# Finish stage of a vision tower: the down product as float32r parts with the weights stationary, taken a step later and turned back by transposes

## The chip, the cores and the metric

One core of a Trainium2 chip runs the whole program. The metric is the device time of the program in microseconds, as the median of several executions. The profile is of one execution.

## The reference, cut to what matters

The program is a two-layer tower over 64 images of 196 patches and a class token (197 tokens of 128 features). The change lies in the last block, the feed-forward part of layer 1, with eight experts of which each token uses two, and a shared expert:

```python
x_flat = x.reshape(n, d)                         # d = 128
shared_out = silu(x_flat @ shared_gate) * (x_flat @ shared_up) @ shared_down
probs = softmax(x_flat @ router)
topk_scores, topk_idx = top_k(probs, 2)          # combine: (n, 8), zero but for the two chosen
gate = silu(einsum('nd,edh->enh', x_flat, W_gate))   # 8 experts of 64 columns
up = einsum('nd,edh->enh', x_flat, W_up)
y = einsum('enh,ehd->end', gate * up, W_down)
out = x + shared_out + einsum('ne,end->nd', combine, y)
```

Ahead of it in the same stage stand the end of the layer-1 mixer (`u * mixed @ Wo + bo + shortcut`) and the layer norm whose result is `x_flat`. All of it is float32.

## The kernel before

The function `finish` does this last block for 198 token rows of 64 images in 33 units (`NU1`) of six tokens (`TU`), so 384 columns (`COL`) in a unit, as three tiles (`NT`) of 128 rows. Each engine runs its own list of work step by step, and semaphores `filled[...]` and `read[...]` tie them: TensorE fills a PSUM bank and counts `filled`, the engine that empties it counts `read`, and `take` lets TensorE into a bank only when its last user has been read. The banks go round in the order of the list `order`, eight banks for 24 names, one of them `spare`. An engine does its list strictly in order.

In step n the front part works on unit n (the `Wo` product `proj`, sum and statistics, rstd on GpSimd, normalised rows `xn` on ScalarE, their transposes `normT`, router), the back part works on unit n-1 (gate and up products, combine weights, down product), and the lead part prepares unit n+1 (transposes `xsT` of its rows, `u` product, transposes `mixT` of the mixer values).

Float32 products are made in two ways. Where the operand is split into a high and a low float32r part (`wide`, `u`), three matmuls of 384 columns (high by high, high by low, low by high) give one product with the weights stationary. Elsewhere (`proj`, `down`, router) the matmul is plain float32 with the data stationary, in pieces of 128 columns, each of which the trace shows as two instructions.

TensorE's list in a step is: `gate0 up0 gate1 up1`, `proj`, `gate2 up2`, `combT` (the combine weights turned), `sh` (shared gate and up together), `gate3 up3`, `bc0` to `bc3` (the weights spread over the hidden rows by a selection matrix, L2022), `xsT`, then the down product: the shared part (L2034) and `down(0)`, `down(1)`, then `normT`, `down(2)`, router, `down(3)` (all L1996), then `u` and `mixT`. For the down product the hidden rows `gu` are the stationary operand, so the result comes out with tokens on the partitions, and VectorE adds it straight to `h3` at the end of the step (L2218); SyncE then stores the unit.

ScalarE's list in a step is: two silus of `u` (L2081), `gate(0)` to `gate(2)` (L2074), the `combT` copy, the silu of the shared gate (L2091), `gate(3)`, three normalising activations `xn` (L2098), the copy of `xsT`, the copy of `normT` to `xnT` (L2104) that the router waits for, and the cast of `xnT` to its high part (L2108).

VectorE's list is: `mixed(0)`, `mixed(1)` (L2127, which `proj` waits for), `up(0)`, the combine weights (they wait for GpSimd's exponential `lexp`, L1974), `up(1)`, the sum into `h3` and its statistics (aggregate L2195), `up(2)`, `shared()` (L2139, which waits for the silu of the shared gate), `up(3)`, four multiplications by `bc` (L2204), the low part of `xsT`, the low part of `xnT`, the choice of experts (L2161 to L2174), the final addition.

GpSimd's list is: rstd and shift, the copy of the next mixer values, a bias addition, `lexp`.

The weight parts for `wide` and `pick` are made from raw loads by VectorE in the stage before, `values_and_mix` (L1754 is one of these operations).

Of the kernel before, what the change touches and what calls it, by code (L numbers as in the profile page):

```python
# [1070 lines left out]
def layer1_weights(m):  # L1071
    return {
        "wv": m.sb("l1_wv", [D, 2 * D]), "bv": m.sb("l1_bv", [TP, 2 * D]), "wu": m.sb("l1_wu", [D, 2 * D]),
        "bo": m.sb("l1_bo", [D, D]), "bu": m.sb("l1_bu", [D, 2]), "wo": m.sb("l1_wo", [D, 2, D]),
        "router": m.sb("l1_router", [D, E1]), 
        "down": m.sb("l1_down", [D, NC1, D]),
        "sdown": m.sb("l1_sdown", [D, D]),
        "expid": m.sb("expert_ids", [D, E1]), "in": m.sem("l1_w_in"),
    }


def layer1_parts(m):
    return {
        "wide": m.sb("l1_wide", [D, 2, 2 * (E1 + 1) * F1], F32R), "pick": m.sb("l1_pick", [D, NC1, D], F32R), "wup": m.sb("l1_wu_parts", [D, 2, 2 * D], F32R),
    }
# [504 lines left out]
def load_layer1(sp, t, w):  # L1590
# [9 lines left out]
        (w["down"][:, :, :], t["L1_ffn_W_down"].rearrange("(i a) h d -> (a h) i d", a=2)),  # L1600
        (w["sdown"][F1:D, :], t["L1_ffn_shared_down"]),
# [4 lines left out]
    assert len(pairs) == 11  # L1606


def values_and_mix(nc, t, keep, w, mixer, vx):

    with ExitStack() as ctx:
# [5 lines left out]
        raw = l.sb("l1_wide_raw", [D, 2 * (E1 + 1) * F1])  # L1617
        pick_in, raw_in = l.sem("v_pick_in"), l.sem("l1_wide_in")
# [11 lines left out]
        with nc.Block() as block:  # L1630

            @block.sync
            def _(sp):
# [10 lines left out]
                sp.dma_start(pick[:, :, :], t["pick"]).then_inc(pick_in, 16)  # L1644
                for it in range(1, B // (2 * nb)):
# [13 lines left out]
            def _(pe):  # L1659
# [29 lines left out]
                pe.wait_ge(w_in, 16 * 11)  # L1689
# [38 lines left out]
            def _(v):  # L1728
                v.sem_inc(prer, nb)
                v.sem_inc(outd, 2)  # L1730
                v.wait_ge(w_in, 16 * 11)
# [24 lines left out]
                v.wait_ge(pick_in, 16)  # L1756
# [4 lines left out]
                with v.Fori(3, B // (2 * nb) - 1) as it:  # L1761
# [5 lines left out]
            def _(act):  # L1767
                act.sem_inc(vr, nb)
                act.sem_inc(outa, 2)
                act.wait_ge(w_in, 16 * 11)  # L1770
# [26 lines left out]
def finish(nc, t, keep, w, mixer, front):  # L1797
# [7 lines left out]
    order = ["gate0", "up0", "gate1", "up1", "proj", "gate2", "up2", "combT", "sh", "gate3", "up3", "bc0", "bc1", "bc2", "bc3", "xsT", "down",  # L1805
             "normT", "router", "u0", "u1", "mixT0", "mixT1", "spare"]
    count = {"xsT": 1, "gate": NC1, "up": NC1, "sh": 1, "u": 2, "mixT": 2, "proj": 1, "combT": 1, "bc": NC1, "normT": 1, "down": 1, "router": 1}
    ahead = {"xsT": 1, "u": 1, "mixT": 1, "proj": 0, "normT": 0, "router": 0, "gate": -1, "up": -1, "sh": -1, "combT": -1, "bc": -1, "down": -1}
    nb = 8
    NS = len(order)  # L1810
    with ExitStack() as ctx:
# [6 lines left out]
        y = l.sb("f_y", [D, 2, COL])  # L1818
# [5 lines left out]
        gu = l.sb("f_hidden", [D, NC1 + 1, COL])  # L1824
# [24 lines left out]
        mvr, veps, rsr, xnr, expr_, cbr = (l.sem(n) for n in ("f_meanvar_ready", "f_vareps_ready", "f_rstd_ready", "f_xn_ready", "f_lexp_ready", "f_split_ready"))  # L1849
        dc, dm, dheld, stored = l.sem("f_comb_steps"), l.sem("f_mask_steps"), l.sem("f_dve_held"), [l.sem(f"f_stored{i}") for i in range(3)]  # L1850
        xhr, xpr, lsr = l.sem("f_high_parts_ready"), l.sem("f_xn_parts_ready"), l.sem("f_lsub_ready")
        sts, shg = l.sem("f_stats_ready"), l.sem("f_shared_gate_ready")
# [8 lines left out]
        def take(pe, n, s):  # L1861

            i = order.index(s) - nb
            while True:
                back = i // NS
                name, k = parts(order[i % NS])
                if name != "spare":
                    unit = n + back + ahead[name]
                    if not isinstance(n, int) or 0 <= unit < NU1:
                        pe.wait_ge(read[name], count[name] * unit + k + 1)  # L1870
                        return
                    if n + back < -1:
                        return
# [7 lines left out]
        def each_step(eng, step):  # L1881
# [8 lines left out]
            step(NU1, NU1 % 3, NU1 // 3, False, False, True)  # L1890

        assert NU1 % 3 == 0

        with nc.Block() as block:

            @block.sync
            def _(sp):
# [9 lines left out]
                def store(n, par):  # L1907

                    wait(sp, read, n, "down")
# [8 lines left out]
                def step(n, par, half, lead, front, backs):  # L1918
# [6 lines left out]
                    if backs:  # L1925
                        store(n - 1, (par + 2) % 3)
# [6 lines left out]
                for n in range(NU1 - 4, NU1 + 1):  # L1933
# [5 lines left out]
            def _(pool):  # L1939
# [7 lines left out]
                pool.wait_ge(cst, 5)  # L1947
# [10 lines left out]

# [328 lines left out]
```

## Time and profile before

| what | value |
|---|---|
| median of 3 runs | 1464.04 us (1462.13 to 1464.86) |
| profiled execution, its own time | 1463.87 us |
| its span from first to last instruction | 1462.0 us |
| TensorE busy | 1335.1 us, 91% of the span |
| VectorE busy | 1036.2 us, 71% |
| ScalarE busy | 868.6 us, 59% |
| GpSimd busy | 564.5 us, 39% |
| mean granted TensorE clock | 0.962 |

Busy time is a mean over stages with different limits. The `finish` stage covers about the last 490 us.

### The profile page before, as it was taken

To read this page: it belongs to the slowest core of one execution; us is meant where nothing else is said; L and a number is where in the kernel's file an instruction comes from. 1 tells how busy PE (TensorE), PEld (TensorE's weight loads), DVE (VectorE), ACT (ScalarE), POOL (GpSimd) and SP (SyncE) were. 2 spreads that over 40 slices of the span, in tenths; PEclk is the share of its full clock that TensorE was granted. 3 is DMA by queue.
4 is the path that set the end of the run, shared out by engine and by line. 5 is a ranking of instruction groups with operands and counts; after the bars stand their busy time and mean duration, and the time that the engine had idled before them with its cause. 6 is when DMAs were issued, how large, how long until landed. Compare 5 with 4: busy or idle time off the path is not lost. (4 is left out here: it accounts for less than half of the span.)

```text
span 1462.0 us, 29356 instructions
## 1 busy us (share of the span) xinstructions
PE 1335.1 (91%) x8974; PEld 1154.7 (79%) x8974; DVE 1036.2 (71%) x3968; ACT 868.6 (59%) x2015; POOL 564.5 (39%) x684
## 2 busy tenths in 40 slices
PE   0989999999979998999997799969999999999998
PEld 0978999999766676666665577759999999999997
DVE  0566788889868888777775673227777777777776
ACT  1656877787655776877777794114444444444443
POOL 1122322233332554544645000015555555555553
PEclk9999999999779999999998899999999999999999
DMA  4422363313125044232322545740111111111110
GB/s 163 171 102 96 106 189 125 139 46 103 46 61 166 24 123 120 88 85 79 102 67 71 141 122 162 241 150 20 48 39 42 48 32 48 36 45 40 40 38 16
DMA packets 171413, 130.91 MB, mean 90 GB/s; under 512 B 10325, under 2 KB 166276, under 8 KB 168628
## 3 DMA queue, kind: packets, MB, share of 16 engines
q1 hardware_dynamic: 171316, 129.70, 29.7%
q8 instruction: 50, 0.82, 0.2%
q14 instruction: 47, 0.39, 0.1%
HBM read 96.87 MB, written 32.81 MB: 89 GB/s over the span
## 5 line engine op out<-in xcount | busy, mean ns | idle before, releaser
L1986 PE MATMUL ps_f<-f_xnT_parts,l_wide 128*128 128x384 f32 x891 | 180.9, 347 | 1.6 <-DVE f_h L2218 1.6
L1974 POOL TENSOR_TENSOR f_lexp<-f_consts,f_lsub 128x24 f32<-128x24 f32 x33 | 137.9, 4178 | 86.9 <-DVE f_lsub L2164 86.9
L1986 PEld LDWEIGHTS ps_f<-f_xnT_parts,l_wide 128*128 128x128 f32 x891 | 152.3, 190 | 4.8 <-issue 1.8
L1239 POOL TENSOR_TENSOR expert_rows_parts<-expert_rows,expert_rows_parts 98x512 fp32r<-98x512 f32 x64 | 82.8, 1294 | 157.6 <-ACT expert_rows_parts L1423 156.3
L2074 ACT ACTIVATE f_gate<-ps_f 128x384 f32<-128x384 f32 x132 | 65.0, 492 | 109.4 <-PE ps_f L1986 108.3
L591 PE MATMUL ps_tokens<-pixelsT,patch_wT 112*128 112x224 f32 (+1 forms) x560 | 118.3, 358 | 1.3 <-ACT pixelsT L749 1.1
L1996 PE MATMUL ps_f<-l_down,f_hidden 128*128 128x128 f32 x792 | 110.2, 283 | 0.0
L591 PEld LDWEIGHTS ps_tokens<-pixelsT,patch_wT 112*128 112x128 f32 (+1 forms) x560 | 102.2, 191 | 3.2 <-ACT pixelsT L749 1.3
L1283 PE MATMUL ps_e_ring<-expert_hidden,e_w 128*128 128x392 f32 x256 | 95.9, 498 | 6.2 <-ACT expert_hidden L1400 6.2
L1996 PEld LDWEIGHTS ps_f<-l_down,f_hidden 128*128 128x128 f32 x792 | 96.0, 192 | 4.1 <-DVE f_hidden L2204 0.2
L1276 PE MATMUL ps_e_hidden<-expert_in,e_w 128*128 128x392 f32 x256 | 96.7, 506 | 1.0 <-DVE expert_in L1500 1.0
L1300 PE MATMUL ps_e_ring<-expert_rows_parts,onehot 98*99 98x256 f32 x512 | 77.9, 298 | 19.9 <-issue 12.4
L1400 ACT ACTIVATE expert_hidden<-ps_e_hidden,e_bias_cols 128x392 f32<-128x392 f32 x128 | 67.9, 584 | 47.0 <-PE ps_e_hidden L1276 47.0
L1300 PEld LDWEIGHTS ps_e_ring<-expert_rows_parts,onehot 98*99 98x99 f32 x512 | 68.1, 175 | 26.0 <-issue 16.0
L1283 PEld LDWEIGHTS ps_e_ring<-expert_hidden,e_w 128*128 128x128 f32 x256 | 46.9, 189 | 47.7 <-issue 20.0
L1707 PE MATMUL ps_v<-toeplitz,mixer_values 99*64 99x198 f32 (+1 forms) x1024 | 76.1, 295 | 6.7 <-ACT mixer_values L1779 1.9
L514 POOL TENSOR_TENSOR ln_var_eps<-ln_meanvar,ln_eps 99x4 f32<-99x4 f32 x64 | 13.1, 205 | 174.3 <-DVE ln_meanvar L910 174.3
L1418 ACT ACTIVATE expert_rows<-ps_e_ring,slot_gate 98x128 f32<-98x128 f32 x256 | 72.9, 366 | 11.7 <-PE ps_e_ring L1291 10.1
L2135 DVE TENSOR_TENSOR f_hidden<-ps_f,f_gate 128x384 f32<-128x384 f32 x132 | 72.7, 550 | 8.5 <-PE ps_f L1986 3.0
L1276 PEld LDWEIGHTS ps_e_hidden<-expert_in,e_w 128*128 128x128 f32 x256 | 49.9, 198 | 36.4 <-issue 4.4
L578 PE MATMUL ps_pixelsT<-ident,pixels_cut 112*112 112x112 f32 (+1 forms) x560 | 67.2, 270 | 12.1 <-POOL attn_weights L502 7.6
L1707 PEld LDWEIGHTS ps_v<-toeplitz,mixer_values 99*64 99x64 f32 x1024 | 59.9, 136 | 23.1 <-DMA toeplitz<-scratch_apad 14.5
(235 smaller groups left out, 3444.3 us busy)
## 6 DMA issues: line engine op xcount, KB each, us to landing
pixels<-in_x SPq DMA_DIRECT2D x24, 1200.5 KB
toeplitz<-scratch_apad SPq DMA_DIRECT2D x128, 153.1 KB
wanted_tokens<-scratch_slots SPq DMA_DIRECT2D x16, 606.4 KB
scratch_h<-front_rows SPq DMA_DIRECT2D x8, 792.0 KB
scratch_xn<-xn SPq DMA_DIRECT2D x8, 792.0 KB
xn_rows<-scratch_xn SPq DMA_DIRECT2D x8, 792.0 KB
h_rows<-scratch_h SPq DMA_DIRECT2D x8, 792.0 KB
front_rows<-scratch_xs SPq DMA_DIRECT2D x16, 396.0 KB
```

Source lines behind the costliest of these rows:

```text
L591: x = nc.tensor.matmul(pO[:, 0:2 * ROWS], wT[0:n * PX, c, :], xT[0:n * PX, u % 2, c, :], start=c == 0, stop=c == len(CH) - 1)
L1239: nc.gpsimd.tensor_tensor(vp[:, b % 2, :, 1, :], vr_[:, b % 2, :, :], vp[:, b % 2, :, 0, :].bitcast(F32), ALU.subtract).then_inc(vlr, 1)
L1276: x = nc.tensor.matmul(hid[2 * (e % 2) + c][:, 0:GI * KTOP], w1[:, e, c * D:(c + 1) * D], ex[:, e, :, :].rearrange("p b k -> p (b k)"), st ...
L1283: x = nc.tensor.matmul(slot(f"out{e}")[:, 0:GI * KTOP], w2[:, e, c, :], hm[:, e % 2, c, :], start=c == 0, stop=c == 1)
L1300: x = nc.tensor.matmul(slot(f"spread{b}")[0:TP, q * 2 * D:(q + 1) * 2 * D], hot[:, b, j, q * TP:(q + 1) * TP], vp[:, b % 2, j, :, :].rearr ...
L1400: x = nc.scalar.activation(hm[:, e % 2, c, :], hid[2 * (e % 2) + c][:, 0:GI * KTOP], ACT.Gelu, bias=bcol[:, c, e:e + 1])
L1418: x = nc.scalar.activation(vr_[:, b % 2, j, :], slot(f"rows{b}")[0:SLOT2, j * D:(j + 1) * D], ACT.Copy, scale=slot_gate[:, bass.ds(c, 1)])
L1707: x = nc.tensor.matmul(o, mixer[0:TP, u * CPU + k, (2 * q + h) * B:(2 * q + h + 1) * B], toep[:, r, h, k, 0:SP - q * TP], start=q == 0, st ...
L1974: nc.gpsimd.tensor_tensor(lexp[:, :, :].rearrange("p j e -> p (j e)"), cons[:, 2, :], lsub[:, :, :].rearrange("p j e -> p (j e)"), ALU.pow ...
L1986: x = nc.tensor.matmul(psum(s)[:, 0:COL], w["wide"][:, a, c], xnp[:, b, :], start=p == 0, stop=p == 2)
L1996: x = nc.tensor.matmul(psum("down")[:, j * D:(j + 1) * D], gu[:, i, j * D:(j + 1) * D], w["down"][:, i, :], start=False, stop=i == NC1 - 1 ...
L2135: nc.vector.tensor_tensor(gu[:, i, :], psum(f"up{i}")[:, 0:COL], gs[:, i, :], ALU.mult).then_inc(read["up"], 1)
```

## The change

The down product is made like the wide ones: `w["downp"]` holds a high and a low float32r part of the down weights (four blocks of 128 hidden rows, and the shared down weights as a fifth block whose upper half is zero), `gup` the two parts of the hidden rows, and 15 matmuls of 384 columns give the result with features on the partitions. This happens one step later than before (unit n-2 in step n), between `gate2 up2` and `combT`. ScalarE copies the result out of PSUM into `xn`, TensorE turns it back by three transposes (`back`) between `sh` and `gate3`, and VectorE adds that to `h3` between `shared()` and `up(3)`. The split of the hidden rows is shared out: ScalarE casts the high parts (blocks 0 and 1 after the `xn` activations, blocks 2 to 4 at the end of its step), GpSimd subtracts for the low part of blocks 0 and 1 (`gate_low`, ahead of `lexp`), VectorE for blocks 2 to 4 (1152 columns, at the end of its step). The hidden rows and the mixed values are now written in place (`gs`, `us`; `gu` and `y` are gone). One more step is added behind the last one. The parts of the down weights are made by VectorE in `values_and_mix`, and their two loads move there.

```diff
-    order = ["gate0", "up0", "gate1", "up1", "proj", "gate2", "up2", "combT", "sh", "gate3", "up3", "bc0", "bc1", "bc2", "bc3", "xsT", "down",
-             "normT", "router", "u0", "u1", "mixT0", "mixT1", "spare"]
+    order = ["gate0", "up0", "gate1", "up1", "proj", "gate2", "up2", "down", "combT", "sh", "back", "gate3", "up3", "bc0", "bc1", "bc2", "bc3",
+             "xsT", "normT", "router", "u0", "u1", "mixT0", "mixT1"]
...
 # values_and_mix, VectorE
+                nc.vector.memset(draw[0:F1, NC1, :], 0.0).then_inc(high, 1)
+                images(3, True)
+                v.wait_ge(high, 3)
+                nc.vector.tensor_copy(w["downp"][:, 1, :, :], draw[:, :, :]).then_inc(high, 1)
+                images(4, True)
+                v.wait_ge(high, 4)
+                nc.vector.tensor_tensor(w["downp"][:, 0, :, :], draw[:, :, :], w["downp"][:, 1, :, :].bitcast(F32), ALU.subtract)
...
 # each_step
+            step(NU1 + 1, (NU1 + 1) % 3, (NU1 + 1) // 3, False, False, False)
+        def late(n):
+            return not isinstance(n, int) or n >= 2
...
 # SyncE
-                    if backs:
-                        store(n - 1, (par + 2) % 3)
+                    if late(n):
+                        store(n - 2, (par + 1) % 3)
...
 # GpSimd
+                def gate_low(u):
+                    pool.wait_ge(ghr, 3 * u + 2)
+                    nc.gpsimd.tensor_tensor(gup[:, 0, 0:2, :], gs[:, 0:2, :], gup[:, 1, 0:2, :].bitcast(F32), ALU.subtract).then_inc(glp, 1)
...
                         bias((par + 1) % 3, half + (par + 1) // 3)
-                    pool.wait_ge(lsr, n + 1)
+                    if backs:
+                        gate_low(n - 1)
+                    pool.wait_ge(dm, 5 * n + 2)
...
 # TensorE
                     if backs:
                         gate_up(2)
+                    if late(n):
+                        take(pe, n, "down")
+                        pe.wait_ge(glp, n - 1)
+                        pe.wait_ge(gld, n - 1)
+                        for i in range(NC1 + 1):
+                            for p, (a, b) in enumerate(((1, 1), (1, 0), (0, 1))):
+                                x = nc.tensor.matmul(psum("down")[:, 0:COL], w["downp"][:, a, i, :], gup[:, b, i, :], start=i == 0 and p == 0, stop=i == NC1 and p == 2)
+                        x.then_inc(filled["down"], 1)
...
                         wide("sh", 2 * NC1 * D)
+                    if late(n):
+                        take(pe, n, "back")
+                        wait(pe, read, n - 2, "down")
+                        for j in range(NT):
+                            x = nc.tensor.transpose(psum("back")[:, j * D:(j + 1) * D], xn[:, j, :], ident[:, :])
+                        x.then_inc(filled["back"], 1)
...
-                    if backs:
-                        take(pe, n, "down")
-                        wait(pe, read, n - 1, "sh")
-                        for j in range(NT):
-                            nc.tensor.matmul(psum("down")[:, j * D:(j + 1) * D], gu[F1:D, NC1, j * D:(j + 1) * D], w["sdown"][F1:D, :], start=j == 0, stop=False, skip_group_check=True)
-                        down(0)
-                        down(1)
...
-                    if backs:
-                        down(2)
...
-                    if backs:
-                        down(3).then_inc(filled["down"], 1)
...
 # ScalarE
+                        if late(n):
+                            act.wait_ge(glp, n - 1)
                         gate(0)
                         gate(1)
+                        if late(n):
+                            act.wait_ge(gld, n - 1)
                         gate(2)
+                    if late(n):
+                        wait(act, filled, n - 2, "down")
+                        nc.scalar.copy(xn[:, :, :].rearrange("p j d -> p (j d)"), psum("down")[:, 0:COL]).then_inc(read["down"], 1)
...
                         for j in range(NT):
                             nc.scalar.activation(xn[:, j, :], h3[:, par, j, :], ACT.Identity, bias=shift[:, j:j + 1], scale=rstd[:, j:j + 1]).then_inc(xnr, 1)
+                    if backs:
+                        wait(act, read, n - 1, "bc1")
+                        nc.scalar.copy(gup[:, 1, 0:2, :], gs[:, 0:2, :]).then_inc(ghr, 1)
...
                         nc.scalar.copy(xnp[:, 1, :], xnT[:, :]).then_inc(xhr, 1)
+                    if backs:
+                        wait(act, read, n - 1, "bc3")
+                        nc.scalar.copy(gup[:, 1, 2:, :], gs[:, 2:, :]).then_inc(ghr, 1)
...
 # VectorE
                         shared()
+                    if late(n):
+                        wait(v, filled, n - 2, "back")
+                        a = h3[:, (par + 1) % 3, :, :].rearrange("p j d -> p (j d)")
+                        nc.vector.tensor_tensor(a, psum("back")[:, 0:COL], a, ALU.add).then_inc(read["back"], 1)
+                    if backs:
                         up(3)
...
                         choose()
                     if backs:
-                        wait(v, filled, u, "down")
-                        p = (par + 2) % 3
-                        a = h3[:, p, :, :].rearrange("p j d -> p (j d)")
-                        nc.vector.tensor_tensor(a, psum("down")[:, 0:COL], a, ALU.add).then_inc(read["down"], 1)
+                        v.wait_ge(ghr, 3 * u + 3)
+                        wait(v, read, u, "sh")
+                        nc.vector.tensor_tensor(gup[:, 0, 2:, :], gs[:, 2:, :], gup[:, 1, 2:, :].bitcast(F32), ALU.subtract).then_inc(gld, 1)
```

## Rows read from the trace of the kernel before

**Rows 1.** Busy time by stretch: us, PE, PEld, DVE, ACT, POOL, granted clock, DMA share, GB/s

```profile
1004.72:1444.38 439.66, 439.66 (x3100) 419.42 (x3099) 342.46 (x1302) 206.45 (x433) 248.16 (x215) 1.00 0.17 40
```

**Rows 2.** Timeline of TensorE over one step: start us, us, what

```profile
1203.40 0.91 PE L1996 MATMUL ps_f<-l_down,f_hidden 128*128 128x128 f32 x6
1204.07 1.30 PE L2058 MATMUL ps_f<-f_xsT_parts,l_wu_parts 128*128 128x384 f32 x6
...
1205.94 2.32 PE L1986 MATMUL ps_f<-f_xnT_parts,l_wide 128*128 128x384 f32 x12
1208.10 1.50 PE L2008 MATMUL ps_f<-l_wo,f_y 128*128 128x128 f32 x12
1209.35 1.29 PE L1986 MATMUL ps_f<-f_xnT_parts,l_wide 128*128 128x384 f32 x6
1210.48 0.49 PE L2015 MATMUL ps_f<-ident,f_split 128*128 128x128 f32 x3
1210.72 1.81 PE L1986 MATMUL ps_f<-f_xnT_parts,l_wide 128*128 128x384 f32 x9
1212.37 0.86 PE L2022 MATMUL ps_f<-f_combT,l_pick 128*128 128x384 f32 x4
...
1213.49 0.93 PE L2034 MATMUL ps_f<-l_sdown,f_hidden 64*128 64x128 f32 x6
...
1215.79 0.49 PE L2041 MATMUL ps_f<-ident,f_xn 128*128 128x128 f32 x3
1216.12 0.83 PE L1996 MATMUL ps_f<-l_down,f_hidden 128*128 128x128 f32 x6
1216.94 0.81 PE L2049 MATMUL ps_f<-l_router,f_xnT 128*128 128x8 f32 x6
1217.60 0.91 PE L1996 MATMUL ps_f<-l_down,f_hidden 128*128 128x128 f32 x6
```

**Rows 3.** Timeline of VectorE over the same step

```profile
1203.71 0.32 DVE L2161 MAX8 f_top<-ps_f 128x8 f32<-128x8 f32 x3
...
1204.90 0.21 DVE L2172 TENSOR_TENSOR f_eq<-expert_ids,f_top_f 128x48 f32<-128x48 f32 x1
...
1205.24 0.55 DVE L2218 TENSOR_TENSOR f_h<-ps_f,f_h 128x384 f32<-128x384 f32 x1
1206.03 1.15 DVE L2127 TENSOR_TENSOR f_y<-ps_f,f_u 128x192 f32<-128x192 f32 x4 [0.23 <-PE ps_f L2064]
...
1211.46 0.32 DVE L2195 BATCH_NORM_AGGREGATE f_meanvar<-f_stats 128x2 f32<-128x6 f32 x3 [0.16 <-DVE f_stats L2190]
...
1213.43 1.95 DVE L2204 TENSOR_TENSOR f_hidden<-f_hidden,ps_f 128x384 f32<-128x384 f32 x4
```

**Rows 4.** Timeline of ScalarE over the same step

```profile
1210.16 0.49 ACT L2074 ACTIVATE f_gate<-ps_f 128x384 f32<-128x384 f32 x1 [1.89 <-PE ps_f L1986]
...
1216.32 0.48 ACT L2104 COPY f_xnT<-ps_f 128x384 f32<-128x384 f32 x1 [1.24 <-PE ps_f L2041]
1216.83 0.51 ACT L2108 CAST f_xnT_parts<-f_xnT 128x384 fp32r<-128x384 f32 x1
```

**Rows 5.** Timeline of GpSimd over the same step

```profile
1204.32 4.18 POOL L1974 TENSOR_TENSOR f_lexp<-f_consts,f_lsub 128x24 f32<-128x24 f32 x1 [2.62 <-DVE f_lsub L2164]
```

**Rows 6.** Groups by line and shape: xcount | busy us, mean ns | idle before, releaser

```profile
L1239 POOL TENSOR_TENSOR expert_rows_parts<-expert_rows,expert_rows_parts 98x512 fp32r<-98x512 f32 x64 | 82.8, 1294 | 157.6 <-ACT expert_rows_parts L1423 156.3
...
L169 ACT CAST xn_parts<-xn_rows 99x512 fp32r<-99x512 f32 x32 | 19.5, 617 | 6.2 <-DMA xn_rows<-scratch_xn 3.1 <-DVE expert_in L1500 3.1
...
L1754 DVE TENSOR_TENSOR l_wide<-l_wide_raw,l_wide 128x1152 fp32r<-128x1152 f32 x1 | 1.3, 1347 | 0.0
```

**Rows 7.** Busy time and granted clock of three short stretches

```profile
1445.30:1446.90 1.60, 0.00 (x0) 0.01 (x1) 1.37 (x9) 0.00 (x0) 1.60 (x1) 1.00 0.00 0
1447.20:1450.70 3.50, 3.50 (x13) 3.50 (x12) 1.49 (x7) 0.98 (x2) 2.26 (x1) 0.52 0.30 56
886.50:889.00 2.50, 0.62 (x4) 0.17 (x2) 0.92 (x2) 2.40 (x3) 0.00 (x0) 1.00 0.02 7
```

More of the change, by code:

```diff
@@ L1730, in _ @@
                 v.sem_inc(outd, 2)
[L1731 removed]
+                v.wait_ge(w_in, 16 * 9)
                 def bias(it, b):
@@ L1797, in finish @@
 def finish(nc, t, keep, w, mixer, front):
-    order = ["gate0", "up0", "gate1", "up1", "proj", "gate2", "up2", "combT", "sh", "gate3", "up3", "bc0", "bc1", "bc2", "bc3", "xsT", "down",
-             "normT", "router", "u0", "u1", "mixT0", "mixT1", "spare"]
-    count = {"xsT": 1, "gate": NC1, "up": NC1, "sh": 1, "u": 2, "mixT": 2, "proj": 1, "combT": 1, "bc": NC1, "normT": 1, "down": 1, "router": 1}
-    ahead = {"xsT": 1, "u": 1, "mixT": 1, "proj": 0, "normT": 0, "router": 0, "gate": -1, "up": -1, "sh": -1, "combT": -1, "bc": -1, "down": -1}
+    order = ["gate0", "up0", "gate1", "up1", "proj", "gate2", "up2", "down", "combT", "sh", "back", "gate3", "up3", "bc0", "bc1", "bc2", "bc3",
+             "xsT", "normT", "router", "u0", "u1", "mixT0", "mixT1"]
+    count = {"xsT": 1, "gate": NC1, "up": NC1, "sh": 1, "u": 2, "mixT": 2, "proj": 1, "combT": 1, "bc": NC1, "normT": 1, "down": 1, "back": 1, "router": 1}
+    ahead = {"xsT": 1, "u": 1, "mixT": 1, "proj": 0, "normT": 0, "router": 0, "gate": -1, "up": -1, "sh": -1, "combT": -1, "bc": -1, "down": -2, "back": -2}
     nb = 8
@@ L1866, in take @@
                 name, k = parts(order[i % NS])
[L1867 to L1873, printed above, removed]
+                unit = n + back + ahead[name]
+                if not isinstance(n, int) or 0 <= unit < NU1:
+                    pe.wait_ge(read[name], count[name] * unit + k + 1)
+                    return
+                if n + back < -1:
+                    return
                 i -= nb
@@ L1907, in store @@
                 def store(n, par):
-                    wait(sp, read, n, "down")
+                    wait(sp, read, n, "back")
                     for r in range(2):
@@ L1932, in _ @@
                         step(3 * it + r + 2, (r + 2) % 3, it + (r + 2) // 3, True, True, True)
-                for n in range(NU1 - 4, NU1 + 1):
+                for n in range(NU1 - 4, NU1 + 2):
                     step(n, n % 3, n // 3, n < NU1 - 1, n < NU1, True)
@@ L1991, in gate_up @@
                         wide(f"up{i}", (NC1 + i) * D)
-                    def down(i):
-                        wait(pe, read, n - 1, f"bc{i}")
-                        for j in range(NT):
-                            x = nc.tensor.matmul(psum("down")[:, j * D:(j + 1) * D], gu[:, i, j * D:(j + 1) * D], w["down"][:, i, :], start=False, stop=i == NC1 - 1, skip_group_check=True)
-                        return x
                     if backs:
@@ L2077, in step @@
                         if not (isinstance(n, int) and n == 0):
-                            wait(act, read, n - 1, "mixT1")
+                            wait(act, filled, n - 1, "proj")
                         for h in range(2):
@@ L2132, in up @@
                         wait(v, read, u, f"gate{i}")
-                        if i == 0 and not (isinstance(n, int) and n < 2):
-                            wait(v, filled, u - 1, "down")
-                        nc.vector.tensor_tensor(gu[:, i, :], psum(f"up{i}")[:, 0:COL], gs[:, i, :], ALU.mult).then_inc(read["up"], 1)
+                        nc.vector.tensor_tensor(gs[:, i, :], psum(f"up{i}")[:, 0:COL], gs[:, i, :], ALU.mult).then_inc(read["up"], 1)
                     def shared():
-                        v.wait_ge(shg, u + 1)
```

93 lines of the change are left out of this document (49 added, 44 removed).

## The prediction

> **What bounds the kernel now.** I read the stage first by stretch: over 439.66 us, which are 31 steps of the finish stage, TensorE is busy for all 439.66 us at full granted clock [rows 1]. A step is 439.66 / 31 = 14.18 us, and none of the other engines is busy for more than 78% of it. Next comes the timeline of TensorE over one step [rows 2]: each start follows the one before with nothing between, so the differences of starts are what each piece costs. They are, from 1203.40: last piece of the down product 0.67, u and mixT together 1.87, four wide products 2.16, proj 1.25, gate2 and up2 1.13, combT 0.24, sh with gate3 and up3 1.65, bc and xsT 1.12, the shared and the first two down pieces 2.30, normT 0.33, third down piece 0.82, router 0.66. The sum is 14.20. Last come the timelines of the three other engines over that step [rows 3 to 5], to see how far each is from being late. They matter more than the shares of busy time: each engine takes its list in order, so a late item delays all behind it.
>
> Below, R is the time at which TensorE ends the router (1203.40 in the step shown), and all times count from it.
>
> **What TensorE gains.** Removed are 0.67 + 2.30 + 0.82 = 3.79 us. The 15 new matmuls have the shape of the wide ones, nine of which start and are through in 1212.37 - 1210.72 = 1.65 us, so 0.183 each and 2.75 together; the three transposes cost 0.24 to 0.33 [rows 2], and I take 0.33. TensorE's own work per step becomes 14.20 - 3.79 + 3.08 = 13.49, a gain of 0.7. The Trainium skill speaks for this part: "Perfetto Trace Analysis", section Optimizing Tensor Performance, says that larger matmuls are more efficient than smaller ones where they are possible. By that rule alone the step would shrink, which is the rival on the faster side below.
>
> **The new cycle.** One step is followed round, from R to the next R, with each engine's list in its new order.
>
> VectorE starts choosing experts at R + 0.31 and is ready for the next item at 1205.24, R + 1.84 [rows 3]. That item was an addition of 0.55; now it is the subtraction over 1152 columns, whose exact shape took 1.35 us once in the trace [rows 6]. Consecutive operations overlap a little (four of 0.55 take 1.95 [rows 3], so 0.47 each), so mixed() starts at about R + 3.15 instead of R + 2.63 and lasts 1.15 [rows 3], to R + 4.30. From an end on one engine to the start on TensorE pass about 0.14 (ScalarE's copy ends at 1216.80 and the router starts at 1216.94 [rows 2, 4]). TensorE could start proj at 1.87 + 2.16 = R + 4.03; it starts at R + 4.45, and ends at 5.70.
>
> Then gate2 and up2 to 6.83, the down product to 9.58, combT to 9.82, sh (a third of the nine, 0.55) to 10.37. ScalarE starts about 0.26 after a product is through (a gate product ends at 1209.35 + 0.55, its silu starts at 1210.16 [rows 2, 4]) and its items of 384 columns follow each other at 0.51 [rows 4]. Ahead of the shared silu stand in its list the new copy of the down result (9.84 to 10.32) and the combT copy (from 10.35), so the silu runs from 10.88 to 11.36. VectorE's shared() waits for it. Before, its statistics ended at 1211.46 + 0.32, R + 8.4 [rows 3], and nothing there changes, since the exponential ends at 1208.50 [rows 5], R + 5.1, and holds the combine weights as before; so VectorE stands for 2.5 us between up(2), done at 8.9, and shared() at 11.40. Then follow back's addition at 11.9, up(3) at 12.4, the bc multiplications from 13.0 at 0.47 each: bc1 is done at 14.0. TensorE's back waits for ScalarE's copy until 10.46, 0.1 late, and holds nobody.
>
> Now the new wait that I take for decisive. ScalarE's cast of blocks 0 and 1 waits for bc1, and behind it are queued the xsT copy and the xnT copy, for which the router waits. A cast of 384 columns takes 0.51 [rows 4] and one of 512 takes 0.617 [rows 6], so 768 take 0.83 and 1152 about 1.15. The cast runs 14.05 to 14.88, the xsT copy from 14.8, the xnT copy from 15.25 to 15.73, the router starts at 15.87 and ends at 16.53. normT itself is done by 13.8 (xn comes from ScalarE behind gate3, from 12.1 to 13.3). TensorE idles some 2.1 us between normT and the router, where 0.82 was covered by the third down piece.
>
> The state at 16.53 is the assumed one: the low part of xnT ends at about R + 0.4 so that choosing starts at R + 0.35, ScalarE's second cast is over at R + 0.85, before VectorE asks for it and before the u silu. The step is therefore 16.53, an addition of 2.35 us. GpSimd subtracts 768 columns in 1.9 (512 take 1.294 [rows 6]), from 14.95 to 16.9, and lsub comes at 17.4: covered, with 0.5 to spare; if it took 2.6 it would only delay lexp, which has slack now.
>
> Thirty steps (n from 2 to 31) are of this kind: +70.5 us. If each of the some ten links is 0.03 off in one direction the sum moves by 9 us; an error of 0.5 us in a step moves it by 15.
>
> **The ends and the stage before.** After bc3 of the last unit came down and the addition. Now come a cast 1.15, the subtraction 1.35, 2.75 of matmuls, a copy, three transposes and an addition with three handovers (about 2.1): 7.35 against 1.8 for what it replaces, the overlap of the list taken off: +5; the step before it has the down product of unit 31 in it, +3. Together +8, between +5 and +12. In the stage before, VectorE gets a copy and a subtraction of 640 columns; between nothing and the 1.35 of the operation with 1152 [rows 6] for each, I take +1.5. The store follows the addition at 12.4 and its buffer is rewritten only at 16.53 + 6.7 = 23.2, so nothing. Moved loads: nothing, they are issued first in their stage and asked for only after three rounds of images.
>
> **The clock.** Behind 1.60 us without a matmul the clock fell to 0.52 for about 3.5 us [rows 7]: 13 matmuls in 3.5 us instead of 19, 1.1 us lost. In another place 1.88 us (2.50 less 0.62) without one changed nothing [rows 7]. The new step has a gap of 2.1 us with only transposes before it and the small router products behind it, so I expect a fall in about half of the steps, and, since 0.42 of it lies in the wait for proj, about 1 us for each: 15 x 1 = +15 between 0 and +35.
>
> **Sum.** 1463.87 + 70.5 + 8 + 1.5 + 15 = 1559 against the profiled execution's own time, which is within 0.2 of the median of 1464.04. Forecast 1558 us.
>
> **Rivals.**
> (1) The clock never falls. Then 1544. For it speaks the stretch at 886.50; against it the one at 1445.30. With a fall in every step: 1580 to 1590, by the same price.
> (2) VectorE and GpSimd block each other. The subtraction over 1152 columns reads two SBUF operands while GpSimd's lexp runs. If it could start only when lexp ends (R + 5.1), proj would move by 5.1 - 1.9 = 3.2 us more in every step: +96, 1640. Against it: the equality operation at 1204.90 reads two SBUF operands too and takes 0.21 inside lexp's 4.18 [rows 3, 5]. The Trainium skill, "SBUF — State Buffer", section Who interferes with whom, has a VectorE instruction with two SBUF inputs and a GpSimd instruction that reads SBUF exclude each other for a whole instruction; by that rule the equality would have waited till 1208.50, and this trace doesn't show it.
> (3) Faster: the cycle does not close. If ScalarE's cast is not what holds xnT, and normT's copy is hidden, TensorE stays the bound at 13.49: 30 x (-0.69) + 9.5 = -11, 1453. It decides from a cycle shorter than 13.87 (9.5 / 30 below 14.18). For it: three engines each have idle time in the step. Against it: the copy between normT and router (1215.79 to 1216.94, 1.15) has no cover left whatever else happens, so even here 14.3 and 1477 is more natural.
> (4) The chain is partly loose, because one of the links (the silu behind two copies, the cast behind bc1) overlaps better than I think: a step of 14.3 to 15.4, 1477 to 1520.
>
> **Chances.** Forecast with some falls 0.50, (1) 0.20 with the clock full and 0.08 with falls throughout, (2) 0.04, (3) 0.06, (4) 0.12. The range that holds eight in ten runs from 1525 to 1598. A measurement of this kernel tells differences of over about 0.2% (3 us) from none: faster 0.06, within it 0.03, slower 0.91.
>
> **What would show it.** In the changed trace: a step of about 16.5 us (17 with falls) from router to router; TensorE idle some 2 us before the router, released by ScalarE's copy L2104's successor, and 0.4 before proj; VectorE idle 2.5 us before the shared multiplication, released by ScalarE's silu; ScalarE's first cast released by VectorE's bc multiplication; 15 matmuls in 2.75 us; stretches of clock 0.5 behind the gap. Wrong would be a cast that starts long before bc1 would allow, or a router that starts 0.8 after normT's last transpose, as it does now.

## Result and the profile after

The changed kernel takes 1571.35 us (median of 4 runs, 1567.61 to 1574.87), the kernel before on the same chip 1464.45 us. The ratio is 1.0729, with an interval of 1.0709 to 1.0748: slower. The profiled execution took 1571.89 us at a span of 1570.1, against 1463.87 and 1462.0 before.

The busy time by stretch of the kernel after (columns as in [rows 1]) holds 30 steps of finish, two stretches within one step, and what follows the 30 steps, from the last u product on. The two lines below it are the same thirty steps and what follows them in the kernel before.

```profile
1008.76:1526.54 517.78, 454.73 (x2641) 436.61 (x2642) 384.75 (x1291) 263.18 (x511) 298.16 (x241) 0.89 0.14 33
1250.34:1255.84 5.50, 5.50 (x27) 5.41 (x26) 5.09 (x20) 2.78 (x5) 4.51 (x2) 0.69 0.19 54
1256.00:1264.00 8.00, 8.00 (x56) 7.84 (x54) 4.94 (x18) 3.10 (x9) 3.94 (x6) 1.00 0.00 0
1526.54:1570.10 43.56, 30.98 (x157) 29.07 (x156) 24.19 (x75) 14.97 (x27) 13.69 (x9) 0.82 0.07 13
```

```profile
1005.39:1431.17 425.78, 425.78 (x3003) 406.25 (x3002) 331.96 (x1261) 200.20 (x420) 242.58 (x210) 1.00 0.17 41
1431.17:1462.00 30.83, 25.39 (x164) 23.93 (x162) 18.33 (x68) 9.18 (x19) 9.75 (x6) 0.93 0.10 19
```

Thirty steps take 517.78 us, 17.26 each on average (28 take 17.1 to 17.3, two take 18.4); the same thirty took 425.78 before. That is 92.0 of the 108.1 us by which the span grew. Another 12.7 come after the thirty steps (43.56 against 30.83), and 3.4 lie ahead of them (1008.76 against 1005.39). TensorE, which was busy for all of its time in these steps [rows 1], is now busy for 454.73 of 517.78, and its granted clock is 0.89 instead of 1.00. Within a step the clock is 0.69 in the 5.5 us behind the router (second line) and 1.00 in the 8 us in the middle (third).

The timeline of TensorE over one step after (compare [rows 2]; the brackets give idle time and what ended it):

```profile
1246.89 0.68 PE L2064 MATMUL ps_f<-ident,f_xn 128*128 128x128 f32 x3
1249.68 0.81 PE L2069 MATMUL ps_f<-l_router,f_xnT 128*128 128x8 f32 x6 [2.11 <-ACT f_xnT L2133]
1250.34 2.00 PE L2076 MATMUL ps_f<-f_xsT_parts,l_wu_parts 128*128 128x384 f32 x6
1252.14 1.49 PE L2082 MATMUL ps_f<-ident,f_mixed 128*128 128x128 f32 x6
1253.28 2.72 PE L2006 MATMUL ps_f<-f_xnT_parts,l_wide 128*128 128x384 f32 x12
1255.84 1.50 PE L2022 MATMUL ps_f<-l_wo,f_u 128*128 128x128 f32 x12
1257.10 1.29 PE L2006 MATMUL ps_f<-f_xnT_parts,l_wide 128*128 128x384 f32 x6
1258.22 2.77 PE L2032 MATMUL ps_f<-f_gate_parts,l_down_parts 128*128 128x384 f32 x15
1260.83 0.49 PE L2038 MATMUL ps_f<-ident,f_split 128*128 128x128 f32 x3
...
1266.86 0.81 PE L2069 MATMUL ps_f<-l_router,f_xnT 128*128 128x8 f32 x6 [2.09 <-ACT f_xnT L2133]
```

Between normT (L2064) and the router (L2069) TensorE now stands for 2.1 us, and ScalarE's copy of normT ends that wait. The timeline of ScalarE (compare [rows 4]) shows why the copy is late:

```profile
1261.91 0.48 ACT L2115 ACTIVATE f_gate<-ps_f 64x384 f32<-64x384 f32 x1
...
1263.13 1.26 ACT L2124 ACTIVATE f_xn<-f_h,f_shift,f_rstd 128x128 f32<-128x128 f32 x3
1265.13 0.83 ACT L2127 CAST f_gate_parts<-f_gate 128x768 fp32r<-128x768 f32 x1 [0.74 <-DVE f_gate L2239]
1265.86 0.47 ACT L2130 CAST f_xsT_parts<-ps_f 128x384 fp32r<-128x384 f32 x1
1266.23 0.48 ACT L2133 COPY f_xnT<-ps_f 128x384 f32<-128x384 f32 x1
```

The copy at 1266.23 stands behind the xsT cast, and both stand behind the new cast of gate blocks, which waits for VectorE's bc multiplication (L2239). The timeline of VectorE (compare [rows 3]) shows that this multiplication is late because the shared one (L2169) waited 2.73 us for ScalarE's silu, which waits for a product made behind the 15 new matmuls:

```profile
1250.12 0.97 DVE L2247 TENSOR_TENSOR f_xnT_parts<-f_xnT,f_xnT_parts 128x384 fp32r<-128x384 f32 x1 [0.30 <-ACT f_xnT_parts L2137]
1251.01 0.30 DVE L2191 MAX8 f_top<-ps_f 128x8 f32<-128x8 f32 x3
...
1252.19 0.21 DVE L2202 TENSOR_TENSOR f_eq<-expert_ids,f_top_f 128x48 f32<-128x48 f32 x1
...
1252.60 1.36 DVE L2252 TENSOR_TENSOR f_gate_parts<-f_gate,f_gate_parts 128x1152 fp32r<-128x1152 f32 x1
1253.87 1.14 DVE L2159 TENSOR_TENSOR f_u<-ps_f,f_u 128x192 f32<-128x192 f32 x4
...
1262.42 0.56 DVE L2169 TENSOR_TENSOR f_gate<-ps_f,f_gate 64x384 f32<-64x384 f32 x1 [2.73 <-ACT f_gate L2115]
...
1264.07 1.95 DVE L2239 TENSOR_TENSOR f_gate<-f_gate,ps_f 128x384 f32<-128x384 f32 x4
```

The waits of the whole stretch (us in total, times, longest) say that it is so in each of the 30 steps:

```profile
DVE f_gate L2169 <- ACT f_gate L2115: 82.2, 30, 2.8
PE ps_f L2069 <- ACT f_xnT L2133: 63.1, 30, 2.1
ACT f_gate_parts L2127 <- DVE f_gate L2239: 22.4, 30, 0.8
```

GpSimd's two items behind the cast (compare [rows 5]) are its new subtraction and lexp:

```profile
1248.86 1.82 POOL L1973 TENSOR_TENSOR f_gate_parts<-f_gate,f_gate_parts 128x768 fp32r<-128x768 f32 x1 [2.66 <-ACT f_gate_parts L2127]
1251.61 4.18 POOL L1994 TENSOR_TENSOR f_lexp<-f_consts,f_lsub 128x24 f32<-128x24 f32 x1 [0.94 <-DVE f_lsub L2194]
```

### The profile page after: what moved, and what is told of

It is laid out like the page before. It is cut to its first block and busy times, and to the rows that moved or that the text cites. A ratio compares the mean times of both kernels' runs of the same rounds, so it can differ in the third digit from the quotient of the medians.

```text
span 1570.1 us, 28970 instructions
## 1 busy us (share of the span) xinstructions
PE 1374.3 (88%) x8578; PEld 1192.3 (76%) x8578; DVE 1095.1 (70%) x4004; ACT 938.8 (60%) x2114; POOL 624.7 (40%) x718
## 5 line engine op out<-in xcount | busy, mean ns | idle before, releaser
L2006 PE MATMUL ps_f<-f_xnT_parts,l_wide 128*128 128x384 f32 x891 | 209.4, 378 | 1.0 <-DVE f_xnT_parts L2247 1.0
L2006 PEld LDWEIGHTS ps_f<-f_xnT_parts,l_wide 128*128 128x128 f32 x891 | 172.3, 215 | 1.1 <-DVE f_xnT_parts L2247 1.1
L2032 PE MATMUL ps_f<-f_gate_parts,l_down_parts 128*128 128x384 f32 x495 | 93.4, 340 | 5.3 <-DVE f_gate_parts L2252 5.3
L1973 POOL TENSOR_TENSOR f_gate_parts<-f_gate,f_gate_parts 128x768 fp32r<-128x768 f32 x33 | 59.9, 1814 | 92.1 <-ACT f_gate_parts L2127 92.1
L1299 PE MATMUL ps_e_ring<-expert_rows_parts,onehot 98*99 98x256 f32 x512 | 77.0, 295 | 21.0 <-issue 13.7
L2032 PEld LDWEIGHTS ps_f<-f_gate_parts,l_down_parts 128*128 128x128 f32 x495 | 88.3, 192 | 5.6 <-issue 5.6
L2069 PE MATMUL ps_f<-l_router,f_xnT 128*128 128x8 f32 x198 | 29.2, 268 | 66.6 <-ACT f_xnT L2133 66.6
L1299 PEld LDWEIGHTS ps_e_ring<-expert_rows_parts,onehot 98*99 98x99 f32 x512 | 67.1, 172 | 26.7 <-issue 17.1
L2069 PEld LDWEIGHTS ps_f<-l_router,f_xnT 128*128 128x128 f32 x198 | 27.1, 207 | 72.0 <-issue 71.2
```

Of the source, the lines that this page charges most:

```text
L1299: x = nc.tensor.matmul(slot(f"spread{b}")[0:TP, q * 2 * D:(q + 1) * 2 * D], hot[:, b, j, q * TP:(q + 1) * TP], vp[:, b % 2, j, :, :].rearr ...
L2006: x = nc.tensor.matmul(psum(s)[:, 0:COL], w["wide"][:, a, c], xnp[:, b, :], start=p == 0, stop=p == 2)
L2032: x = nc.tensor.matmul(psum("down")[:, 0:COL], w["downp"][:, a, i, :], gup[:, b, i, :], start=i == 0 and p == 0, stop=i == NC1 and p == 2)
L2069: x = nc.tensor.matmul(psum("router")[:, j * E1:(j + 1) * E1], xnT[:, j * D:(j + 1) * D], w["router"][:, :], start=True, stop=True)
```

## Experiments

The theory: the cycle of the prediction, that is the chain of waits from one router to the next, made longer by a falling clock. Its rivals: VectorE and GpSimd hold each other; or the work of the split itself is what costs, wherever it stands. Edits are against the changed kernel unless said otherwise.

**1. Fill the gap before the router**, to price the clock alone. The fillers are matmuls whose result nobody reads: they write the router's PSUM tile, which the router then starts anew.

```diff
 take(pe, n, "router")
+if late(n):
+    for _ in range(11):
+        nc.tensor.matmul(psum("router")[:, 0:COL], w["wide"][:, 1, 0:D], w["wide"][:, 1, D:D + COL], start=True, stop=True)
```

> The changed kernel with 11 matmuls of 384 columns more per step, made between normT and the router into the router's bank, where TensorE now stands for 2.1 us waiting for ScalarE's copy of normT; their result is overwritten. Theory A (the clock falls behind that gap and makes u, mixT and the four wide products take 5.5 us where 4.0 is their price at full clock): the fillers take 2.0 us, fit into the gap, the clock stays full, and the step falls from 17.17 us to about 16.5, where VectorE's subtraction and the mixed values are the bound ahead of proj: 1571 - 30 x 0.65 = about 1551 us. Theory B (the clock does not matter, or follows something else): no change within 3 us. Theory C (the fillers are in the way of the router): slower by up to 0.2 us a step, 1577.

Measured: 1545.95 us, ratio to the kernel before 1.0564 (1.0526 to 1.0601; so too in the ratios below). The busy time by stretch and the timeline of TensorE in it:

```profile
1003.07:1500.27 497.20, 472.37 (x2971) 441.90 (x2972) 382.61 (x1291) 260.41 (x511) 299.06 (x241) 1.00 0.14 34
```

```profile
1248.92 2.17 PE L2069 MATMUL ps_f<-l_wide 128*128 128x384 f32 x11
1251.18 0.84 PE L2072 MATMUL ps_f<-l_router,f_xnT 128*128 128x8 f32 x6
1251.87 1.30 PE L2079 MATMUL ps_f<-f_xsT_parts,l_wu_parts 128*128 128x384 f32 x6
...
1256.68 1.60 PE L2022 MATMUL ps_f<-l_wo,f_u 128*128 128x128 f32 x12 [0.76 <-DVE f_u L2162]
```

At a full clock a step is 497.20 / 30 = 16.57 us. The clock had cost 517.78 - 497.20 = 20.6 us, 0.69 a step. It costs no more because the slow stretch hid another wait: u takes 1.30 instead of 2.00, but now TensorE waits 0.76 for VectorE ahead of proj. The rest of the longer step is the cycle through the other engines, not TensorE's own work.

**2. ScalarE's cast of blocks 0 and 1 moved behind the two xnT items**, to test the queue at the router.

```diff
-if backs:
-    wait(act, read, n - 1, "bc1")
-    nc.scalar.copy(gup[:, 1, 0:2, :], gs[:, 0:2, :]).then_inc(ghr, 1)
 ... (xsT cast, xnT copy, xnT cast)
+if backs:
+    wait(act, read, n - 1, "bc1")
+    nc.scalar.copy(gup[:, 1, 0:2, :], gs[:, 0:2, :]).then_inc(ghr, 1)
```

> The changed kernel with ScalarE's cast of the hidden blocks 0 and 1 moved behind the xnT copy and the xnT cast in its list. Theory A (the cast, waiting for VectorE's bc1, holds the copy for which the router waits): the router starts 1.4 us earlier after proj's end, the gap before it shrinks to about 0.7 us, the clock stays full, mixed and proj come at their full-clock times; GpSimd's subtraction and so lexp come 1.5 us later, which is just hidden. Step about 14.8 us, 1571 - 30 x 2.4 = 1500 us; if the clock still falls in every step 1530. Theory B (the down product standing ahead of sh and gate3 on TensorE is what holds everything, the cast only shares its delay): a step of 16.5 or more, 1551 or more.

Measured: 1526.84 us, ratio 1.0417 (1.0377 to 1.0458). From its stretch of 30 steps, and from the timelines of its TensorE, VectorE and GpSimd:

```profile
1006.95:1484.62 477.67, 435.72 (x2642) 410.85 (x2641) 377.97 (x1291) 259.17 (x512) 303.45 (x240) 0.95 0.15 36
```

```profile
1244.61 0.81 PE L2069 MATMUL ps_f<-l_router,f_xnT 128*128 128x8 f32 x6 [0.66 <-ACT f_xnT L2130]
1245.73 1.46 PE L2076 MATMUL ps_f<-f_xsT_parts,l_wu_parts 128*128 128x384 f32 x6 [0.32 <-DVE f_xsT_parts L2243]
```

```profile
1247.25 0.65 DVE L2202 TENSOR_TENSOR f_eq<-expert_ids,f_top_f 128x48 f32<-128x48 f32 x1
```

```profile
1245.82 2.02 POOL L1973 TENSOR_TENSOR f_gate_parts<-f_gate,f_gate_parts 128x768 fp32r<-128x768 f32 x1 [2.48 <-ACT f_gate_parts L2137]
```

The gap before the router fell from 2.11 to 0.66, and 40 us of the thirty steps went (517.78 less 477.67). That is less than the 1500 us expected at a full clock, and close to the 1530 for a clock that still falls: a new wait of 0.32 for the xsT part appeared, and the clock is 0.95. The moved cast also moved GpSimd's subtraction, into the choosing of experts: the equality there takes 0.65 instead of 0.21, as it starts while the subtraction runs.

**3. No split of the gate products**: both casts and both subtractions left out, so the down product is made of constant parts (set to zero once, at the start) and the result lacks it. All matmuls remain; the waits for the parts, not shown here, go with the split.

```diff
-    nc.scalar.copy(gup[:, 1, 0:2, :], gs[:, 0:2, :]).then_inc(ghr, 1)      # ScalarE
 ...
-    nc.scalar.copy(gup[:, 1, 2:, :], gs[:, 2:, :]).then_inc(ghr, 1)
 ...
-    gate_low(n - 1)                                                         # GpSimd
 ...
-    nc.vector.tensor_tensor(gup[:, 0, 2:, :], gs[:, 2:, :], gup[:, 1, 2:, :].bitcast(F32), ALU.subtract)
```

> The changed kernel without the split of the hidden rows: both casts on ScalarE and both subtractions (GpSimd, VectorE) are left out, the parts hold zeros from the start, and the 15 matmuls, the copy, the three transposes and the addition stay. It leaves the down product out of the result. Theory A (the split's places in the lists are what costs, and what stays is TensorE's own order with an uncovered copy between normT and the router): step 14.2 to 14.4 us, about 1482 us, still not below the kernel before, because 0.8 us stand open ahead of the router. Theory B (wide down product gains its 0.7 us once the split is gone): step 13.5, about 1458 us.

Measured: 1505.99 us, ratio 1.0285 (1.0251 to 1.032). Its thirty steps, and the start of u in three that follow each other:

```profile
1004.99:1468.86 463.87, 434.53 (x2642) 414.05 (x2642) 331.49 (x1261) 209.10 (x450) 243.78 (x210) 0.94 0.15 37
```

```profile
1068.22 1.32 PE L2073 MATMUL ps_f<-f_xsT_parts,l_wu_parts 128*128 128x384 f32 x6 [0.32 <-DVE f_xsT_parts L2230]
...
1082.83 1.54 PE L2073 MATMUL ps_f<-f_xsT_parts,l_wu_parts 128*128 128x384 f32 x6 [0.32 <-DVE f_xsT_parts L2230]
...
1099.03 1.32 PE L2073 MATMUL ps_f<-f_xsT_parts,l_wu_parts 128*128 128x384 f32 x6 [0.32 <-DVE f_xsT_parts L2230]
```

This is above what I expected by 24 us: its steps take 14.6 and 16.2 us nearly by turns (16 of the 30 are long), and the clock is 0.94, although the gap before the router is only 0.66 here. That gap, and the 0.32 behind the router, are the same in short and long steps.

**4. GpSimd's subtraction replaced by a memset of the same tile**, which reads nothing; the low part of blocks 0 and 1 is therefore missing from the result. `hold` waits for the same semaphore. This is the test of engines that hold each other.

```diff
-    pool.wait_ge(ghr, 3 * u + 2)
-    nc.gpsimd.tensor_tensor(gup[:, 0, 0:2, :], gs[:, 0:2, :], gup[:, 1, 0:2, :].bitcast(F32), ALU.subtract).then_inc(glp, 1)
+    hold(pool, ghr, 3 * u + 2, held)
+    nc.gpsimd.memset(gup[:, 0, 0:2, :].bitcast(F32), 0.0).then_inc(glp, 1)
```

> The changed kernel with GpSimd's subtraction of blocks 0 and 1 replaced by a memset of the same tile, which reads nothing; it leaves the low part of these two blocks out. In the changed kernel VectorE's subtraction of xnT took 0.97 us where it took 0.56 before, and it ended as GpSimd's subtraction did. Theory A (VectorE with two SBUF inputs is held while GpSimd reads SBUF): 0.56 us again, choosing starts 0.35 us earlier, but the step hardly shortens (by 0 to 0.2 us, 0 to 6 us in all), since TensorE at low clock is what holds proj. Theory B (it is a wait for something else): 0.97 us as now.

Measured: 1565.78 us (2 runs), ratio 1.0689 (1.0644 to 1.0734). VectorE's timeline in it, and its thirty steps:

```profile
1243.81 0.56 DVE L2247 TENSOR_TENSOR f_xnT_parts<-f_xnT,f_xnT_parts 128x384 fp32r<-128x384 f32 x1 [0.29 <-ACT f_xnT_parts L2137]
```

```profile
1002.27:1520.13 517.86, 454.72 (x2642) 436.35 (x2642) 376.94 (x1291) 263.13 (x511) 265.45 (x240) 0.89 0.14 33
```

The xnT subtraction takes 0.56 instead of 0.97: it had been held. Whether by GpSimd's reading or by its mere running the run can't say, since the memset takes 0.74 and is over before the subtraction starts. But the thirty steps take 517.86 us, as before the edit; the 5.6 us by which the median is lower lie ahead of them. In the changed kernel the blocking is real and costs nothing, because at the fallen clock TensorE is late enough itself: the mixed values are done at 1253.87 + 1.14 = 1255.01, and proj starts at 1255.84.

**5. and 6. Experiments 3 and 2 with four fillers each** (`range(4)` in the edit of experiment 1), to take the clock out of both; what 3 leaves out is left out here too.

> The kernel without the split (both casts and both subtractions left out, so without the down product in its result) with 4 filler matmuls of 384 columns between normT and the router. Without fillers its steps take by turns 14.6 and 16.2 us. Theory A (the longer ones are those behind whose gap of 1 us the clock fell, the shorter ones the order's own length): all steps 14.6 us, 1506 - 30 x 0.8 = 1482 us. Theory B (the turns come from a wait that comes round every second step): they stay, 1506 us.

> The kernel with the cast of blocks 0 and 1 behind the xnT copy, with 4 filler matmuls of 384 columns between normT and the router. Its steps take 15.7 and 16.2 us without them. Theory A (at full clock TensorE waits for VectorE ahead of proj: choosing, the subtraction of 1152 columns and the mixed values end 4.9 us after u starts, and 9.4 us lie between proj's end and the next u): steps of 15.6 us, so 1527 - 9 = 1518 us. Theory B (TensorE's low clock is all that holds these steps): 14.9 us, 1497 us.

Measured: 1480.69 us, ratio 1.0108 (1.0076 to 1.014), and 1518.93 us, ratio 1.0372 (1.0337 to 1.0406). Their stretches of 30 steps, without the split and then with the late cast:

```profile
1007.24:1447.06 439.82, 428.56 (x2762) 408.36 (x2762) 329.50 (x1261) 208.47 (x450) 244.07 (x210) 1.00 0.16 39
```

```profile
1004.70:1475.37 470.67, 436.64 (x2763) 407.93 (x2762) 377.88 (x1291) 258.35 (x512) 303.42 (x240) 1.00 0.15 36
```

At a full clock a step is then 16.57 us as changed, 15.69 with the cast late, 14.66 without any split. The alternation of experiment 3 was the clock: it is gone with the fillers, and 25 us with it. In experiment 2 the clock was the smaller part of the miss: at a full clock I had expected 14.8 and it is 15.69, as TensorE waits about 0.8 for VectorE ahead of proj there too.

**7. The down product moved instead**: all of the split is kept, every cast and subtraction, and the order is changed. Blocks 0 to 2 come behind xsT, 3 and 4 between normT and the router, where the third down piece stood before [rows 2]; the rest moves to fit. ScalarE's cast of blocks 0 and 1 stays where it was, ahead of the xsT and xnT copies. (The edit is shortened and partly told in comments.)

```diff
+order = [..., "combT", "sh", "gate3", "up3", "bc0", ..., "xsT", "down", "normT", "router", "u0", "u1", "back", "mixT0", "mixT1"]
 # TensorE: blocks 0 to 2 behind xsT, then normT, then
+    down(3)
+    down(4).then_inc(filled["down"], 1)
 # ScalarE: the copy of the down result behind the xnT cast
 # VectorE: low part of blocks 2 to 4 behind the next step's up(0),
 #          low part of xnT behind choose(), addition of back last
```

> The changed kernel with the same work in another order: the down product behind xsT (three blocks ahead of normT, two between normT and the router), its copy on ScalarE behind the xnT cast, the three transposes between u and mixT, the addition on VectorE behind the choice of experts, the low part of xnT behind that choice too, and the subtraction of blocks 2 to 4 behind up(0) of the next step. Theory A (the down product ahead of sh and gate3, and the copy of normT without cover, are what make the step long; the split itself fits into the lists): no gap ahead of the router, full clock, step 14.2 us with VectorE's longer list as the bound, between 13.8 and 14.6; with some 11 us for the longer end and the stage before 1475 us, between 1463 and 1487. Theory B (the split's work on VectorE, ScalarE and GpSimd is too much wherever it stands): 15.3 us or more, 1508 us or more.

Measured: 1469.21 us (10 runs), ratio 1.0034 (1.0015 to 1.0053). Its 30 steps, TensorE around the router, and ScalarE's cast of blocks 0 and 1:

```profile
1009.99:1433.61 423.62, 412.01 (x2639) 387.25 (x2639) 366.38 (x1289) 256.68 (x510) 298.01 (x241) 1.00 0.16 40
```

```profile
1206.08 1.30 PE L2017 MATMUL ps_f<-f_gate_parts,l_down_parts 128*128 128x384 f32 x6
1207.56 0.81 PE L2073 MATMUL ps_f<-l_router,f_xnT 128*128 128x8 f32 x6 [0.18 <-ACT f_xnT L2143]
...
1210.67 2.35 PE L2008 MATMUL ps_f<-f_xnT_parts,l_wide 128*128 128x384 f32 x12 [0.18 <-DVE f_xnT_parts L2261]
```

```profile
1205.85 0.82 ACT L2137 CAST f_gate_parts<-f_gate 128x768 fp32r<-128x768 f32 x1
```

A step is 14.12 us, 3.1 less than in the changed kernel, with the same work on every engine. In these two profiles it is even a little under the old step of 14.19. The cast still stands ahead of the copies, but it no longer waits for bc: the shared silu no longer stands behind the down product, and VectorE goes through its list without the wait of 2.73. Several things moved at once here, and no run tells what each is worth. What is left lies after the thirty steps, 39.2 us against 30.8, and 4.6 us ahead of them, a part that varies from run to run (below).

**8. The same with both last waits removed**: ScalarE copies normT ahead of xsT, and VectorE makes xnT's low part right behind lsub (edit against experiment 7).

```diff
+nc.scalar.copy(xnT[:, :], psum("normT")[:, 0:COL])    # now ahead of the xsT cast
 nc.vector.tensor_tensor(lsub[:, :, :], lg, ..., ALU.subtract).then_inc(dm, 1)
+nc.vector.tensor_tensor(xnp[:, 0, :], xnT[:, :], xnp[:, 1, :].bitcast(F32), ALU.subtract).then_inc(xpr, 1)
```

> The kernel with the down product behind xsT, with two items exchanged: ScalarE copies normT ahead of xsT, and VectorE makes the low part of xnT right behind the first subtraction of the choice of experts. Its steps took 14.07 us, of which TensorE stood 0.18 ahead of the router for ScalarE's copy and 0.18 ahead of the gate products for VectorE's low part. Theory A (these two waits are what keeps TensorE from its own 13.5 to 13.7 us): step 13.7 to 13.85, 1469 - 30 x 0.3 = 1460 us, 0.3% below the kernel before. Theory B (VectorE's list, which is nearly full, is the bound, and the waits only move): 14.0 to 14.1, 1468 us.

Measured: 1463.21 us (11 runs) against 1464.09 (15 runs), ratio 0.9997 (0.9985 to 1.0009): no difference. Its 30 steps and what follows them:

```profile
1008.93:1427.56 418.63, 413.76 (x2638) 387.08 (x2638) 372.24 (x1289) 253.96 (x511) 306.65 (x241) 1.00 0.17 40
1427.56:1465.50 37.94, 28.15 (x158) 25.63 (x158) 23.29 (x76) 15.11 (x28) 14.80 (x9) 0.96 0.11 20
```

A step is 13.95 us, between the two theories: 13.7 to 13.85 was expected if the two waits were all, 14.0 to 14.1 if VectorE's list was the bound. TensorE is busy for 413.76 / 30 = 13.79 of it. Thirty steps give back 425.78 - 418.63 = 7.2 us, and the end takes 37.94 - 30.83 = 7.1.

## Why the forecast came out as it did

Forecast 1558 us, measured 1571.35, inside the range of 1525 to 1598. The mechanism was the predicted one; three sizes were off, each too small. By term, forecast and then measured: the cycle at a full clock 70.5 and 71.4 (30 x 2.38), the clock 15 and 20.6, the ends 8 and 12.7, the stage before 1.5 and 3.4.

**The cycle.** Shown, by experiment 1: at a full clock the step is 16.57, predicted 16.53. The links of the changed kernel agree in kind, counted from R = 1250.34: TensorE waits 2.1 before the router (predicted 2.1), VectorE 2.73 before the shared multiplication (2.5), and the cast is released by bc. But two parts were off in opposite directions. Choosing starts at R + 0.67, not R + 0.35, since the xnT subtraction took 0.97 while GpSimd's subtraction ran; so proj starts later, in experiment 1 at 1256.68 - 1251.87 = 4.81 instead of 4.45. From proj on, the 15 matmuls take 2.61, not 2.75, and in the changed kernel the shared silu starts 6.07 behind proj's start (6.20 in experiment 1) instead of 6.43, since the two copies ahead of it are done sooner. The close fit of the whole is in part luck: these two largely cancel.

**The clock.** This term was too small: 15 us in the sum, 20.6 by experiment 1. I took a fall in half of the steps at 1 us each; it falls in all thirty, and costs 0.69, because a slower u and mixT hide a wait for VectorE that is there anyway. The branch with falls throughout had 1580 to 1590 at 0.08: it was the true branch, priced too high per step. By the prediction's own price of 1 us a step it would have been 1544 + 30 = 1574; the range written down doesn't follow from it. So the nearness of the forecast owes something to luck here too: too few falls, each priced too high.

**The ends.** Predicted +8, measured +12.7. In the timelines of the end, the last down product takes 4.93 behind an idle time of 5.27, and VectorE's subtraction 1.82 instead of 1.36, beside GpSimd's:

```profile
1560.15 4.93 PE L2032 MATMUL ps_f<-f_gate_parts,l_down_parts 128*128 128x384 f32 x15 [5.27 <-DVE f_gate_parts L2252]
1558.18 1.82 DVE L2252 TENSOR_TENSOR f_gate_parts<-f_gate,f_gate_parts 128x1152 fp32r<-128x1152 f32 x1 [1.22 <-ACT f_gate_parts L2140]
```

I priced the matmuls at the full clock; after this wait they don't get it (the granted clock over these 4.93 us is 0.54). The two differences, 2.2 and 0.5, make up over half of the 4.7 us by which the term was short; the rest I have not placed.

**The stage before.** Predicted +1.5, measured 3.4; but over the runs of this study, in which that stage is the same, the first u product starts anywhere from 974.67 to 982.39. So the cost of the change in that stage can't be told from this variation.

**The rivals.** The branch whose clock never falls had 1544; experiment 1, which makes it so, measures 1545.95. That the chain is partly loose (1477 to 1520) is refuted by experiment 1. That TensorE stays the bound fails in the changed kernel, yet experiments 7 and 8 show steps of 14.12 and 13.95: a part of the gain that the wider product was to make on TensorE, 0.24 of 0.7 a step, can be had, and the order decides whether one sees it. Rival (2) priced blocking at 3.2 us a step through lexp. lexp holds nobody: the equality takes 0.21 and the subtraction over 1152 columns 1.36 within its 4.18. GpSimd's subtraction does hold VectorE, by experiment 4. The Trainium skill, "SBUF — State Buffer", section Who interferes with whom, has a VectorE instruction with two SBUF inputs contend with a GpSimd instruction that reads SBUF; the subtraction agrees with that, with 0.97 against 0.56, and lexp, which has two SBUF operands of 24 columns, does not.

**Where the 107 us are.** Step by step at a full clock: of 16.57 - 14.19 = 2.38 us a step, 0.88 is the cast's place, 1.03 the rest of the split, and 0.47 what remains without a split. The clock adds 0.69. These parts are of this order of the work alone: with the down product late, a step with all of the split in it is no longer than the old one. What the split alone costs in that order no run shows.

**Open.** Why lexp holds nobody (in experiment 8 it is held itself, when it starts beside VectorE's xnT subtraction: 4.50 us instead of 4.18); which of the moves of experiment 7 brought how much; and whether the end can be shortened, which the last kernel would need in order to win.

## What to carry to other kernels

When work is moved from the busy engine to the others, follow one step round all the queues before counting matmuls: here TensorE was to gain 0.7 us a step, and each step lost 3.1. The down product, put ahead of the shared gate, made the hidden rows late, and a cast that waits for them stood ahead of the item that the router waits for. Moving the cast alone gave back 0.88 of it at a full clock; moving the down product and what hangs on it gave back all. A product moved out of a gap that it used to cover opens that gap; look for where the old pieces stood, and put the new ones there. If a gap stays, price it twice, for itself and for the clock behind it, and take off what the slower stretch hides.

## What the hardware showed that I had not expected

The clock can fall behind short gaps. In experiment 3 the waits round the router are 0.66 and 0.32 us, and about every second step takes 1.6 us more, with a granted clock of 0.94 over the thirty steps; four more matmuls of 384 columns there, and it is 1.00 throughout. In [rows 7] a gap of 1.88 us had done nothing. The length of the gap alone doesn't decide, then, and in experiment 3 it is the same ahead of short and long steps. One difference is what stands round the gap: here transposes before it and the router's eight-column products behind, there matmuls of 256 columns before it and of 198 behind. No run tests whether that is the cause.

A VectorE operation with two SBUF inputs that starts while GpSimd's subtraction runs is held: 0.97 instead of 0.56, 0.65 instead of 0.21, 1.82 instead of 1.36. The price follows the part of GpSimd's time that is left, less some 0.15 us: 0.41 to 0.46 where 0.56 to 0.60 was left, and 0.27 in a step of experiment 8 where 0.41 was left. So it depends on where the two fall, not on their size. The xsT subtraction, whose other input is in PSUM, runs inside GpSimd's subtraction in the changed kernel (at 1266.44) and takes its usual 0.56. It goes the other way too: in experiment 2 GpSimd's subtraction starts while VectorE's xnT subtraction runs, and takes 2.02 instead of 1.82.
